# Row stores on SyncE, three scan steps swapped by ScalarE, stacked LoRA rows and a moved weight split in a two-layer sequence kernel

## The chip, the cores and the metric

The kernel runs on one core of a Trainium2 chip. The metric is device time in microseconds (us) of one execution. In the text PE is TensorE's matmul side, PEld its weight loads, DVE is VectorE, ACT is ScalarE, and SP is SyncE, which here only issues transfers.

## What is computed

The input x has 32 batches, 64 channels (heads) and 1024 positions. Two layers are added to it in turn.

```
# layer 1, for each head h: a causal convolution with a kernel made of 64 damped modes
K[h, l] = 2 Re sum_n Ct[h, n] exp(dtA[h, n] * l)
y       = causal_conv(x, K) + x * D[h];   y = 0 from the batch's length on
x       = x + y
# layer 2, for each row of 1024: a dense layer with bias and a low-rank part chosen by batch
h = x @ A[slot(batch)]          # 1024 -> 16
x = x + x @ W.T + b + 2 * (h @ Bm[slot(batch)])
```

## The kernel before

**First layer.** The 1024 positions are cut into ND = 8 blocks of 128. The heads are cut into NG = 8 groups of G = 8. Group 0 is convolved directly, from windows read back out of DRAM (`direct`). For groups 1 to 7 the convolution inside a block is a product with a Toeplitz tile (`toep`, loaded from the DRAM rows `kpad`), and what earlier blocks hand on goes through 64 complex states for each head. Each group takes these stages:

- ACT makes the phases (`turns`, in two halves of four heads), DVE wraps them (`wrap`), ACT takes their sine (`sines`), and DVE makes magnitudes and powers from them (`magnitude`, `powers`, `rotation`).
- PE multiplies (`make_v`, L440), ACT copies (`copy_v`), PE injects x into the states (`inject`, L454), and ACT copies the states out (`copy_u`, L675).
- PE makes the group's convolution rows (`make_k`), ACT takes them to `krow` (`k_rows`) and issues their store to DRAM (L707). SP later loads them as a Toeplitz tile (`load_toep`, L340).
- DVE steps the states through the blocks in a scan. There are four scans, `UNITS = ((1, 2), (3, 4), (5, 6), (7,))`, each with six steps. A step multiplies the state by its real factor, adds, multiplies the swapped halves (real against imaginary) by the cross factor, and adds. In scans 0 and 3 (`scan`) DVE reads the halves crossed over, in two instructions (L990, L991). In scans 1 and 2 (`scan_swapped`) ACT copies the halves over first (`swap`, L686 and L687), and DVE multiplies once (L1016).
- PE makes the outputs (`outputs`, L527 and L532) into two PSUM banks, and ACT takes them back (`take_y`, L722). Group 7 is last and is made in another bank (L508, L513); its second part waits for scan 3.

The functions `beside_a` to `beside_d` hang other DVE work between the steps of the scans.

**Second layer.** W and x are split into a high and a low part, and PE makes three products: high by high (L610), low x by high W (L615), high x by low W (L627). There are 16 tiles of 128 rows, two to a turn of the loop. ACT rounds the high parts (`split_w`, `split_x`), DVE subtracts for the low ones (`low_w`, `low_x`). DVE makes the tiles' input (`make_x1`, and for the first tile `x1_early` and `x1_last`, which use each piece as it comes). The low-rank part: PE makes four partial sums of h for each tile in `psY` (`lora_h`, L594), DVE adds and masks them and writes them in three pieces, high, low, high, under each other in `h_stk` (`stack_h`, eight instructions for each tile), `stack_b` does the like for Bm, and one last matmul of each half (L631) adds them with the bias.

**Order.** The order on every engine is written out by hand, and semaphores hold the data dependencies. Each engine and SP's queue run their list in order, so a wait holds back all that is behind it. `krow` and `toep` have two buffers each, `window` has four. SP issues in this order around the change: rows of group 0, windows 0 to 3, `load_toep(1)`, `load_toep(2)`, `load_x(5)`, windows 4 to 7, `load_x(6)`, `load_x(7)`, `load_toep(3)`, the three parts of W, `load_toep(4)` to `(7)`. Between the last matmul of the first layer and the first of the second stand `WARM_TILE` dummy matmuls (L586).

## Time and profile before

| what | value |
|---|---|
| time, median of 3 runs | 337.46 us (337.3 to 338.7) |
| time of the profiled execution | 339.59 us |
| its span, first to last instruction | 337.8 us |
| what lies around the span | 1.79 us |
| mean granted TensorE clock | 0.995 |

The profiled execution took 2.13 us more than the median of the runs. All times with decimals in the argument are positions in the span of the profiled execution.

### The profile page before, as it was taken

To read this page: it belongs to the slowest core of one execution; us is meant where nothing else is said; L and a number is where in the kernel's file an instruction comes from. 1 tells how busy PE (TensorE), PEld (TensorE's weight loads), DVE (VectorE), ACT (ScalarE), POOL (GpSimd) and SP (SyncE) were. 2 spreads that over 40 slices of the span, in tenths; PEclk is the share of its full clock that TensorE was granted. 3 is DMA by queue.
4 is the path that set the end of the run, shared out by engine and by line. 5 is a ranking of instruction groups with operands and counts; after the bars stand their busy time and mean duration, and the time that the engine had idled before them with its cause. 6 is when DMAs were issued, how large, how long until landed. Compare 5 with 4: busy or idle time off the path is not lost.

```text
span 337.8 us, 5429 instructions
## 1 busy us (share of the span) xinstructions
PE 316.8 (94%) x1806; PEld 263.9 (78%) x1806; DVE 248.9 (74%) x428; ACT 178.1 (53%) x298; POOL 4.6 (1%) x18
## 2 busy tenths in 40 slices
PE   0597999999999998899999999999999999999996
PEld 0496999988898887678778788788788788788784
DVE  6998699898899999799796395495595494594510
ACT  5989777689787884702803604505406307208202
POOL 0400000000000000000000000000000000000000
PEclk9999999999999999799999999999999999999999
DMA  7900899007802261032342152241241331422003
GB/s 225 419 32 5 251 333 406 10 0 262 356 8 64 62 196 56 0 126 62 125 162 87 62 171 78 68 171 71 98 150 62 136 113 71 159 81 106 18 0 124
DMA packets 23383, 42.11 MB, mean 125 GB/s; under 512 B 2616, under 2 KB 14280, under 8 KB 21962
## 3 DMA queue, kind: packets, MB, share of 16 engines
q1 hardware_dynamic: 23138, 41.66, 34.9%
q10 hardware_dynamic: 232, 0.29, 0.2%
q8 instruction: 7, 0.11, 0.1%
q14 instruction: 6, 0.05, 0.0%
HBM read 33.48 MB, written 8.46 MB: 124 GB/s over the span
## 4 chain that ended last, share of the span: by engine, by line
PE 73%; DVE 13%; ACT 8%; issue 3%; DMA 1%; ACTq 0%; DVEq 0%
PE psU L610 18%; PE psU L615 18%; PE psU L627 18%; PE psY L497 4%; PE psV L540 3%; PE psU L454 3%; PE psY L594 2%; PE psU L631 2%; PE psV L440 2%; ACT turn L649 2%; ACT sx L687 1%; ACT x L722 1%; ACT sx L686 1%; DVE w_lo L967 1%; DMA prm<-par 1%
## 5 line engine op out<-in xcount | busy, mean ns | idle before, releaser
L871 ACT ACTIVATE res<-psU 128x512 f32<-128x512 f32 x32 | 18.4, 598 | 126.2 <-PE psU L631 126.1
L610 PE MATMUL psU<-w_hi,xs_hi 128*128 128x512 f32 x256 | 64.0, 403 | 2.4 <-ACT xs_hi L890 2.4
L627 PE MATMUL psU<-w_lo,xs_hi 128*128 128x512 f32 x256 | 64.9, 395 | 0.0
L615 PE MATMUL psU<-w_hi,xs_lo 128*128 128x512 f32 x256 | 64.5, 398 | 0.0
L610 PEld LDWEIGHTS psU<-w_hi,xs_hi 128*128 128x128 f32 x256 | 49.1, 192 | 14.8 <-issue 2.8
L615 PEld LDWEIGHTS psU<-w_hi,xs_lo 128*128 128x128 f32 x256 | 47.5, 188 | 12.5 <-issue 1.6
L627 PEld LDWEIGHTS psU<-w_lo,xs_hi 128*128 128x128 f32 x256 | 48.2, 188 | 11.6
L1250 DVE TENSOR_TENSOR xs_lo<-xt,xs_hi 128x1024 fp32r<-128x1024 f32 x16 | 19.6, 1225 | 23.0 <-ACT xs_hi L852 22.5
L1240 DVE TENSOR_TENSOR zt<-x,mask 128x1024 f32 (+1 forms) x15 | 30.0, 1999 | 1.4 <-DVE xt L1243 1.2
L527 PE MATMUL psY<-x,toep 128*128 128x256 f32 x96 | 29.5, 389 | 1.5 <-ACT x L722 1.5
L649 ACT ACTIVATE turn<-cst,tmp 128x128 int32<-128x128 f32 x64 | 25.9, 481 | 1.5 <-ACT krow L701 1.2
L532 PE MATMUL psY<-st,pows 128*128 128x224 f32 x96 | 26.2, 355 | 0.2
L1260 DVE TENSOR_TENSOR b_stk<-b_raw,b_stk 32x1024 fp32r<-32x1024 f32 x16 | 19.5, 1217 | 7.4 <-ACT b_stk L859 7.1
L454 PE MATMUL psU<-x,vin 128*128 128x224 f32 x112 | 22.6, 355 | 0.6 <-issue 0.6
L540 PE MATMUL psV<-cst 128*128 128x256 f32 x36 | 10.6, 468 | 11.9 <-DVE modes L1061 11.9
L454 PEld LDWEIGHTS psU<-x,vin 128*128 128x128 f32 x112 | 20.8, 190 | 0.9 <-issue 0.8
L532 PEld LDWEIGHTS psY<-st,pows 128*128 128x128 f32 x96 | 18.1, 190 | 3.4 <-DVE st L1018 0.5
L1269 DVE COPY h_sum<-psY 32x128 f32<-32x128 f32 x16 | 4.5, 279 | 22.0 <-PE psY L594 21.7
L527 PEld LDWEIGHTS psY<-x,toep 128*128 128x128 f32 x96 | 17.3, 190 | 3.7 <-ACT x L722 3.1
L1243 DVE TENSOR_TENSOR xt<-xt,zt 128x1024 f32<-128x1024 f32 x15 | 18.4, 1226 | 1.6
L722 ACT ACTIVATE x<-psY 128x512 f32<-128x512 f32 x28 | 16.4, 593 | 5.5 <-PE psY L497 2.8
L540 PEld LDWEIGHTS psV<-cst 128*128 128x128 f32 x36 | 8.6, 242 | 13.5 <-issue 11.9
(150 smaller groups left out, 423.4 us busy)
## 6 DMA issues: line engine op xcount, KB each, us to landing
x<-xT SPq DMA_DIRECT2D x8, 1024.0 KB, 9.4
xt<-xB SPq DMA_DIRECT2D x16, 512.0 KB, 4.2
out<-res SPq DMA_DIRECT2D x32, 256.0 KB, 2.0
window<-kdir SPq DMA_DIRECT2D x8, 512.0 KB, 7.0
toep<-kpad SPq DMA_DIRECT2D x7, 512.0 KB, 3.8
w_raw<-wT SPq DMA_DIRECT2D x1, 2048.0 KB, 7.6
w_raw<-wT SPq DMA_DIRECT2D x2, 1024.0 KB, 10.7
a_raw<-loraA SPq DMA_DIRECT2D x32, 64.0 KB, 1.8
```

What stands on the lines that cost most here:

```text
L454: mm = pe.matmul(psU[:, c, 0:(ND - 1) * B], vin[:, c, :], x[:, q * G + c, 0:(ND - 1) * B], start=True, stop=True)
L527: pe.matmul(psY[:, at % 2, k * 256:(k + 1) * 256], toep[g % 2][:, c, :], x[:, g * G + c, :], start=True, stop=False)
L532: mm = pe.matmul(psY[:, at % 2, k * 256 + B:(k + 1) * 256], pows[PB[g]][:, c, 1:NJ], states(g)[:, c, :, :].rearrange("p d b -> p (d b)"), ...
L540: pe.matmul(psV[:, 0, 0:256], cst[:, C_EYE:C_EYE + P], cst[:, 0:256], start=True, stop=True)
L610: pe.matmul(acc(u, cols), xs_hi[u][:, c, :], w_hi[:, c, cols], start=(c == 0), stop=False)
L615: pe.matmul(acc(u, cols), xs_lo[u][:, c, :], w_hi[:, c, cols], start=False, stop=False)
L627: pe.matmul(acc(u, cols), xs_hi[u][:, c, :], w_lo[:, c, cols], start=False, stop=False)
L649: a = act.activation(turn[gen_at[q] % 3][:, c, :], cst[:, C_J + 1:C_J + NJ], ACT.Identity, bias=cst[:, C_OFF:C_OFF + 1], scale=rate[:, q * ...
L722: act.activation(x[:, g * G + 2 * r:g * G + 2 * r + 2, :], y, ACT.Copy).then_inc(y_taken, 1)
L1240: dve.tensor_tensor(zt[:], z, m, ALU.mult).then_inc(z_masked, 1)
L1250: dve.tensor_tensor(xs_lo[u][:].rearrange("p d f -> p (d f)"), xt[u][:].rearrange("p d b h -> p (d b h)"), xs_hi[u][:].rearrange("p d f -> ...
L1260: dve.tensor_tensor(b_stk[u][64:96, :], b_raw[u][:], b_stk[u][0:32, :].bitcast(F32), ALU.subtract).then_inc(b_ready, 1)
```

## The change

There are four edits.

1. The DRAM store of the rows of groups 1 to 7 leaves ACT's `k_rows` and becomes `store_row` on SP. It is put behind window 3 (rows 1 and 2), behind `load_x(7)` (3 and 4), behind the last part of W (5), and ahead of `load_toep(5)` (6) and `load_toep(7)` (7).
2. Steps 4 to 6 of scan 0 are swapped by ACT. ACT's `sines(5)` goes ahead of the second half of `turns(6)`. DVE's `rotation(6)` and `wrap(6)` go from scan 1 to the end of scan 0. The two scan functions become one.
3. `low_w(2)` goes from the fourth step of scan 3 behind the first part of `x1_early`, and `low_w(0)` from there behind `make_x1(1)`.
4. The two tiles of a turn are stacked at once: `stacks` works on both with instructions of twice the length, writes no separate full-precision copy, leaves the two high pieces to ACT (`round_h`), and has `stack_b` of the second tile ahead of its last instruction.

The core of the diff (declarations and renamings left out):

```diff
         b_stk = [sb(f"b_stk{u}", [KB, L], F32R) for u in range(2)]
-        h_stk = [sb(f"h_stk{u}", [KB, P], F32R) for u in range(2)]
...
-        SWAPPED = (False, True, True, False)
-        STEP_OPS = tuple(4 if s else 5 for s in SWAPPED)
...
+        SWAP_FROM = (4, 1, 1, ND)
+        SCAN = range(1, ND - 1)
+
+        def step_ops(k, d):
+            return 4 if d >= SWAP_FROM[k] else 5
+
+        def scan_at(k, d):
+            return sum(step_ops(j, e) for j in range(k + 1) for e in SCAN if (j, e) < (k, d))
...
-        HS = CG + 4
+        HS = CG + 2
...
                     sp.wait_ge(k_stored[k_at[i // G] % 2], k_kept(i // G))
                 src = bass.AP(tensor=kdir.tensor, offset=i * (Q + L) + 1, ap=[[1, P], [1, L]])
                 sp.dma_start(window[:, i % 4, :], src).then_inc(in_win[i % 4], 16)
+
+            def store_row(q):
+                u = k_at[q] % 2
+                sp.wait_ge(krow_ready, k_at[q] * 3 + 3)
+                if q - ND_DIR > 1:
+                    sp.wait_ge(toep_ready[q % 2], (q - ND_DIR) // 2 * 16)
+                sp.dma_start(kpad[q % 2, :, Q:2 * Q].rearrange("(s k) j -> k s j", s=2),
+                             krow[u][0:P:32]).then_inc(k_stored[u], 16)
 
             def load_toep(q):
...
             for i in range(4):
                 load_window(i)
+            store_row(1)
+            store_row(2)
             load_toep(1)
             load_toep(2)
             load_x(5)
...
                 load_window(i)
             load_x(6)
             load_x(7)
+            store_row(3)
+            store_row(4)
             sp.wait_ge(coef_ready, 4)
             sp.wait_ge(lam_ready, 2)
...
             load_w(1)
             load_w(2)
+            store_row(5)
             load_toep(4)
+            store_row(6)
             load_toep(5)
             load_toep(6)
+            store_row(7)
             load_toep(7)
 
 
...
-                        pe.wait_ge(h_step, t * HS + HS)
+                        pe.wait_ge(h_step, i * HS + HS)
                         pe.wait_ge(b_ready, t + 1)
-                    pe.matmul(acc(u, cols), h_stk[u][:, :], b_stk[u][:, cols],
+                    pe.matmul(acc(u, cols), h_stk[:, u, :], b_stk[u][:, cols],
                               start=False, stop=True).then_inc(out_ready, 1)
...
-                if q >= ND_DIR:
-                    act.wait_ge(krow_ready, k_at[q] * 3 + 3)
-                    if q - ND_DIR > 1:
-                        act.wait_ge(toep_ready[q % 2], (q - ND_DIR) // 2 * 16)
-                    act.dma_start(kpad[q % 2, :, Q:2 * Q].rearrange("(s k) j -> k s j", s=2),
-                                  krow[u][0:P:32]).then_inc(k_stored[u], 16)
...
             take_y(0, 1)
             copy_u(3)
             turns(5, range(4, G))
+            swap(0, 4)
             k_rows(3)
             turns(6, range(0, 4))
+            swap(0, 5)
             take_y(0, 2)
             copy_v(4)
+            sines(5)
+            swap(0, 6)
             turns(6, range(4, G))
-            sines(5)
             take_y(0, 3)
             copy_u(4)
             swap(1, 1)
...
+            def round_h(i):
+
+                act.wait_ge(h_step, i * HS + CG + 1)
+                act.activation(h_stk[0:32, :, :], h_sum[:], ACT.Copy).then_inc(h_hi, 1)
+                act.activation(h_stk[64:96, :, :], h_sum[:], ACT.Copy).then_inc(h_hi, 1)
...
                 t = i * 2
+                round_h(i)
                 for u in range(2):
...
+                for d in SCAN:
+                    done = scan_at(k, d)
+                    swap_made = d >= SWAP_FROM[k]
                     if done:
                         dve.wait_ge(scan_step, done)
                     dve.tensor_tensor(sa[:, 0:n, :], s[:, :, d - 1, :], own, ALU.mult).then_inc(scan_step, 1)
-
-                    dve.tensor_tensor(sx[0:N, 0:n, :], s[N:P, :, d - 1, :], cross[N:P], ALU.mult).then_inc(scan_step, 1)
-                    dve.tensor_tensor(sx[N:P, 0:n, :], s[0:N, :, d - 1, :], cross[0:N], ALU.mult).then_inc(scan_step, 1)
+                    if not swap_made:
+
+                        dve.tensor_tensor(sx[0:N, 0:n, :], s[N:P, :, d - 1, :], cross[N:P], ALU.mult).then_inc(scan_step, 1)
+                        dve.tensor_tensor(sx[N:P, 0:n, :], s[0:N, :, d - 1, :], cross[0:N], ALU.mult).then_inc(scan_step, 1)
                     dve.wait_ge(scan_step, done + 1)
                     dve.tensor_tensor(s[:, :, d, :], s[:, :, d, :], sa[:, 0:n, :], ALU.add).then_inc(scan_step, 1)
                     beside(d, 0)
-                    dve.wait_ge(scan_step, done + 4)
-                    dve.tensor_tensor(s[:, :, d, :], s[:, :, d, :], sx[:, 0:n, :], ALU.add).then_inc(scan_step, 1)
-                    beside(d, 1)
...
+                    if swap_made:
+                        dve.wait_ge(swapped, swaps(k, d))
+                        dve.tensor_tensor(sx[:, 0:n, :], sx[:, 0:n, :], cross, ALU.mult).then_inc(scan_step, 1)
+                        dve.wait_ge(scan_step, done + 3)
+                        dve.tensor_tensor(s[:, :, d, :], s[:, :, d, :], sx[:, 0:n, :], ALU.subtract).then_inc(scan_step, 1)
+                    else:
+                        dve.wait_ge(scan_step, done + 4)
+                        dve.tensor_tensor(s[:, :, d, :], s[:, :, d, :], sx[:, 0:n, :], ALU.add).then_inc(scan_step, 1)
                     beside(d, 1)
...
+                if (d, after) == (6, 1):
+                    rotation(6)
+                    wrap(6)
 
             def beside_b(d, after):
-                if (d, after) == (1, 1):
-                    wrap(6)
-                if (d, after) == (2, 1):
-                    rotation(6)
                 if (d, after) == (3, 0):
...
             def beside_d(d, after):
-                if (d, after) == (4, 0):
-                    low_w(2)
+                pass
...
+            def stacks(t, i):
+
+                dve.wait_ge(h_ready, t + 2)
+                own = cst[0:2 * R, C_BM:C_BM + P].unsqueeze(1).to_broadcast([2 * R, 2, P])
                 h = h_sum[:]
 
-                dve.tensor_copy(h, psY[0:32, u, 0:P]).then_inc(h_step, 1)
+                dve.tensor_copy(h, psY[0:32, :, 0:P]).then_inc(h_step, 1)
                 for k in range(1, CG):
-                    dve.wait_ge(h_step, t * HS + k)
-                    dve.tensor_tensor(h, psY[32 * k:32 * k + 32, u, 0:P], h, ALU.add).then_inc(h_step, 1)
-                dve.wait_ge(h_step, t * HS + CG)
-                dve.tensor_tensor(h_f32[:], h, own, ALU.mult).then_inc(h_step, 1)
-                dve.tensor_tensor(h_stk[u][0:32, :], h, own, ALU.mult).then_inc(h_step, 1)
-                dve.tensor_tensor(h_stk[u][64:96, :], h, own, ALU.mult).then_inc(h_step, 1)
-                dve.wait_ge(h_step, t * HS + CG + 3)
-                dve.tensor_tensor(h_stk[u][32:64, :], h_f32[:], h_stk[u][0:32, :].bitcast(F32),
+                    dve.wait_ge(h_step, i * HS + k)
+                    dve.tensor_tensor(h, psY[32 * k:32 * k + 32, :, 0:P], h, ALU.add).then_inc(h_step, 1)
+                dve.wait_ge(h_step, i * HS + CG)
+                dve.tensor_tensor(h, h, own, ALU.mult).then_inc(h_step, 1)
+                stack_b(t + 1, 1, i)
+                dve.wait_ge(h_step, i * HS + CG + 1)
+                dve.wait_ge(h_hi, i * 2 + 2)
+                dve.tensor_tensor(h_stk[32:64, :, :], h, h_stk[0:32, :, :].bitcast(F32),
                                   ALU.subtract).then_inc(h_step, 1)
 
             x1_early(slice(0, EARLY), 1, 2 + (NG - 1) * YQ)
+            low_w(2)
             low_w(3)
-            low_w(0)
             x1_early(slice(EARLY, LATE), 2, NG * YQ)
             x1_last()
             low_x(0, 0)
             dve.wait_ge(y_taken, 2 + NG * YQ)
             make_x1(1, 1, 0)
+            low_w(0)
             low_x(1, 1)
             for g in (1, 4, 5, 6, 7):
                 low_w(g)
...
             with dve.Fori(0, NT // 2 - 1) as i:
                 t = i * 2
-                pair_first(t, i)
+                stacks(t, i)
                 make_x1(t + 2, 0, i + 1)
...
```

## Rows read from the trace of the kernel before

**Rows 1.** The page's first part: engine, busy us (share of the span), instructions.
```profile
PE 316.8 (94%) x1806; PEld 263.9 (78%) x1806; DVE 248.9 (74%) x428; ACT 178.1 (53%) x298; POOL 4.6 (1%) x18
```
**Rows 2.** Stretches: length, busy us of PE, PEld, DVE, ACT, POOL, clock, DMA share, GB/s.
```profile
137.00:138.00 1.00, 1.00 (x4) 0.81 (x3) 1.00 (x2) 1.00 (x2) 0.00 (x0) 0.50 0.00 0
...
162.80:334.70 171.90, 171.85 (x925) 136.31 (x923) 103.73 (x165) 59.10 (x83) 0.00 (x0) 1.00 0.28 99
```
**Rows 3.** PE in order of time: start, length, work [idle before it and its releaser].
```profile
129.96 3.29 PE L513 MATMUL psU<-st,pows 128*128 128x224 f32 x16
...
136.47 5.54 PE L610 MATMUL psU<-w_hi,xs_hi 128*128 128x512 f32 x16 [2.35 <-ACT xs_hi L890]
```
**Rows 4.** DVE in order of time, from scan 3 to the first two tiles.
```profile
123.79 1.22 DVE L967 TENSOR_TENSOR w_lo<-w_raw,w_hi 128x1024 fp32r<-128x1024 f32 x1
...
129.47 0.42 DVE L996 TENSOR_TENSOR st<-st,sx 128x256 f32<-128x256 f32 x1
...
132.62 2.35 DVE L967 TENSOR_TENSOR w_lo<-w_raw,w_hi 128x1024 fp32r<-128x1024 f32 x2
...
135.76 0.23 DVE L1233 TENSOR_TENSOR xt<-xt,zt 128x64 f32<-128x64 f32 x1
...
141.98 1.23 DVE L1250 TENSOR_TENSOR xs_lo<-xt,xs_hi 128x1024 fp32r<-128x1024 f32 x1 [1.19 <-ACT xs_hi L852]
```
**Rows 5.** DVE in order of time, scans 0 to 2.
```profile
52.78 0.69 DVE L990 TENSOR_TENSOR sx<-st,lam_cross 64x512 f32<-64x512 f32 x1
...
62.15 1.23 DVE L948 TENSOR_TENSOR pows<-pows,turn 128x1024 f32<-128x1024 f32 x1 [1.41 <-ACT turn L656]
...
67.98 0.69 DVE L1011 TENSOR_TENSOR sa<-st,lam_own 128x512 f32<-128x512 f32 x1
...
80.03 1.23 DVE L948 TENSOR_TENSOR pows<-pows,turn 128x1024 f32<-128x1024 f32 x1 [0.86 <-ACT turn L656]
...
90.86 0.69 DVE L1016 TENSOR_TENSOR sx<-sx,lam_cross 128x512 f32<-128x512 f32 x1 [0.97 <-ACT sx L687]
...
112.47 0.69 DVE L1018 TENSOR_TENSOR st<-st,sx 128x512 f32<-128x512 f32 x1
```
**Rows 6.** ACT in order of time, beside scans 0 and 1.
```profile
38.19 0.62 ACTq L707 DMA_DIRECT2D kpad<-krow  x1
...
54.24 0.36 ACT L699 ACTIVATE krow<-psV 128x254 f32<-128x254 f32 x1
...
55.51 1.65 ACT L649 ACTIVATE turn<-cst,tmp 128x128 int32<-128x128 f32 x4 [0.61 <-ACT krow L701]
...
66.67 0.92 ACT L675 ACTIVATE st<-psU 128x896 f32<-128x896 f32 x1 [0.59 <-PE psU L454]
...
90.20 0.63 ACT L687 ACTIVATE sx<-st 64x512 f32<-64x512 f32 x1
```
**Rows 7.** Transfers of windows 3 and 4, issued at 34.2 and 43.1 us: KB, us to landing.
```profile
window<-kdir SPq DMA_DIRECT2D x1, 512.0 KB, 8.1
...
window<-kdir SPq DMA_DIRECT2D x1, 512.0 KB, 8.9
```
**Rows 8.** SP's queue in order of time: start, length, what it issued.
```profile
41.39 1.01 SPq L340 DMA_DIRECT2D toep<-kpad  x2
...
43.14 6.42 SPq L332 DMA_DIRECT2D window<-kdir  x4
```
**Rows 9.** PE in order of time, the matmuls that need window 4 first.
```profile
52.35 4.79 PE L497 MATMUL psY<-x,window 128*128 128x256 f32 x32
```
**Rows 10.** DVE in order of time, the low-rank rows of the first turn.
```profile
150.16 0.28 DVE L1269 COPY h_sum<-psY 32x128 f32<-32x128 f32 x1
...
152.27 0.28 DVE L1278 TENSOR_TENSOR h_stk<-h_f,h_stk 32x128 fp32r<-32x128 f32 x1
```
**Rows 11.** PEld in order of time, the weight load that waits for them.
```profile
155.89 0.19 PEld L631 LDWEIGHTS psU<-b_stk,h_stk 98*128 98x128 f32 x1
```
**Rows 12.** The chain of work that ended last, the second turn's first sixteen matmuls.
```profile
162.82 3.74 PE psU L610 x16
```

More of the change, by code:

```diff
@@ L137, in conv_then_lora @@
         b_stk = [sb(f"b_stk{u}", [KB, L], F32R) for u in range(2)]
-        h_stk = [sb(f"h_stk{u}", [KB, P], F32R) for u in range(2)]
+        h_stk = sb("h_stk", [KB, 2, P], F32R)
         bias_in, bias_hi = scratch[ones_rows, 0, :], scratch[ones_rows, 1, :]
@@ L170, in conv_then_lora @@
         a_f = [sb("a_f0", [P, ND, 2 * R], stack=two), None]
-        h_sum = sb("h_sum", [2 * R, P], stack=two)
-        h_f32 = sb("h_f32", [2 * R, P], stack=two)
+        h_sum = sb("h_sum", [2 * R, 2, P], stack=two)
         xt[1] = sb("xt1", [P, ND, 2, H], stack=two)
@@ L253, in conv_then_lora @@
         h_step = sem("h_step")
+        h_hi = sem("h_hi")
         out_ready = sem("out_ready")
@@ L262, in conv_then_lora @@
         PB = (4, 1, 0, 2, 3, 4, 1, 0)
[L263 to L267 removed]
+        SWAP_FROM = (4, 1, 1, ND)
[4 more added lines that the diff above has]
+            return sum(step_ops(j, e) for j in range(k + 1) for e in SCAN if (j, e) < (k, d))
         def scan_done(g):
[L270 removed]
+            return scan_at(UNIT_OF[g], ND)
         def swaps(k, d):
[L273 removed]
+            return 2 * sum(e >= SWAP_FROM[j] for j in range(k + 1) for e in SCAN if (j, e) <= (k, d))
         GEN = (1, 0, 2, 3, 4, 5, 6, 7)
@@ L977, in scan @@
                 groups = UNITS[k]
-                base, n = scan_base(k), G * len(groups)
+                n = G * len(groups)
                 s = st[:, SLOT[groups[0]] * G:SLOT[groups[0]] * G + n, :, :]
@@ L983, in scan @@
                 dve.wait_ge(u_copied, (groups[-1] - ND_DIR) * 2 + 2)
-                for d in range(1, ND - 1):
-                    done = base + 5 * (d - 1)
+                for d in SCAN:
+                    done = scan_at(k, d)
+                    swap_made = d >= SWAP_FROM[k]
                     if done:
@@ L994, in scan @@
                     beside(d, 0)
-                    dve.wait_ge(scan_step, done + 4)
-                    dve.tensor_tensor(s[:, :, d, :], s[:, :, d, :], sx[:, 0:n, :], ALU.add).then_inc(scan_step, 1)
-                    beside(d, 1)
-            def scan_swapped(k, beside):
-                groups = UNITS[k]
-                base, n = scan_base(k), G * len(groups)
-                s = st[:, SLOT[groups[0]] * G:SLOT[groups[0]] * G + n, :, :]
-                heads = slice(groups[0] * G, groups[0] * G + n)
-                own = lam_own[:, heads].unsqueeze(2).to_broadcast([P, n, B])
-                cross = lam_cross[:, heads].unsqueeze(2).to_broadcast([P, n, B])
-                dve.wait_ge(u_copied, (groups[-1] - ND_DIR) * 2 + 2)
-                for d in range(1, ND - 1):
-                    done = base + 4 * (d - 1)
-                    dve.wait_ge(scan_step, done)
-                    dve.tensor_tensor(sa[:, 0:n, :], s[:, :, d - 1, :], own, ALU.mult).then_inc(scan_step, 1)
-                    dve.wait_ge(scan_step, done + 1)
-                    dve.tensor_tensor(s[:, :, d, :], s[:, :, d, :], sa[:, 0:n, :], ALU.add).then_inc(scan_step, 1)
-                    beside(d, 0)
-                    dve.wait_ge(swapped, swaps(k, d))
-                    dve.tensor_tensor(sx[:, 0:n, :], sx[:, 0:n, :], cross, ALU.mult).then_inc(scan_step, 1)
-                    dve.wait_ge(scan_step, done + 3)
-                    dve.tensor_tensor(s[:, :, d, :], s[:, :, d, :], sx[:, 0:n, :], ALU.subtract).then_inc(scan_step, 1)
+                    if swap_made:
[6 more added lines that the diff above has]
+                        dve.tensor_tensor(s[:, :, d, :], s[:, :, d, :], sx[:, 0:n, :], ALU.add).then_inc(scan_step, 1)
                     beside(d, 1)
@@ L1024, in _ @@
             dve.memset(zero, 0.0).then_inc(zeros_made, 1)
-            for u in range(2):
-                dve.memset(h_stk[u][ones_rows, :].bitcast(F32), 1.0).then_inc(ones_made, 1)
+            dve.memset(h_stk[ones_rows, :, :].bitcast(F32), 1.0).then_inc(ones_made, 1)
             for u in range(NPB):
@@ L1197, in beside_d @@
             def beside_d(d, after):
-                if (d, after) == (4, 0):
-                    low_w(2)
+                pass
             scan(0, beside_a)
-            scan_swapped(1, beside_b)
+            scan(1, beside_b)
             magnitude(7)
             powers(7)
-            scan_swapped(2, beside_c)
+            scan(2, beside_c)
             dve.wait_ge(bias_step, 3)
```

22 lines of the change are left out of this document (6 added, 16 removed).

## The prediction

> **What bounds the kernel now.** I read the page's busy shares first. PE is busy for 94% of the span, DVE for 74% [rows 1]. So the bound is PE, and a change elsewhere pays only where PE waits.
>
> The stretches say where nothing is to be had. From 162.8 to 334.7 us PE is busy for 171.85 of 171.90 us [rows 2]. The loop over the tiles is pure PE time. Work that DVE or ACT saves there is worth nothing, and what they add costs nothing until PE waits.
>
> PE in order of time shows the one long wait that remains behind the warm-up: 2.35 us ahead of the first matmul of the second layer, on the first tile's high part [rows 3]. From there the chain of waits runs backwards through ACT's last rounding, the four small DVE instructions of the first tile, two `low_w` in 2.35 us, and all of scan 3, with DVE busy throughout [rows 4]. So from 115 to 136 us DVE sets the pace. Going further back, DVE has three larger gaps in scans 0 and 1: 1.41 us for the sine of group 5, 0.86 us for that of group 6, and 0.97 us for the swap of step 6 of scan 1 [rows 5]. All three end on ACT. Before 91 us ACT and DVE set the pace in turn.
>
> **The moved weight split.** `low_w(2)` leaves scan 3. It is one instruction of 1.22 us, and two in a row take 2.35 [rows 4], so it frees 1.15 us ahead of the end of scan 3. Behind the scan the first tile's chain had two `low_w` (3 and 0) and has two (2 and 3), so nothing is added there. `low_w(0)` now lies behind `make_x1(1)`, where DVE waited 1.19 us for ACT [rows 4]. It fills that gap at no cost. Without that cover it would delay the low-rank rows by 1.15 us, and they have slack (below). The price on the path is **-1.15 us**. PE allows it: its last matmuls of the first layer start at 129.96 and take 3.29 us, and then it stands idle [rows 3].
>
> **The row stores.** On ACT each cost 0.61 us between the rows and the next instruction [rows 6]. Seven go, 4.3 us of ACT. Where ACT is ahead this is worth nothing. It counts at three places: the rows of group 4 (ahead of `take_y(1, 0)` and the sine of group 6), of group 5 (ahead of the swap of step 5) and of group 6 (ahead of the second swap of scan 2).
>
> SP now waits for these rows. Behind `store_row(1)` and `(2)` stand two Toeplitz loads, which waited for these stores anyway. Behind 3 and 4 stands `load_toep(3)`, which waits for the outputs of group 1, made later than the rows of group 4. Behind 5 and 6 stand Toeplitz loads that wait for outputs of groups 2 and 3, and behind 7 the last one. All of these have 2 us or more to spare.
>
> One place is tight. Window 3 went out at 34.2 and took 8.1 us, so it landed at 42.3 [rows 7]. The rows of group 1 are ready at 38.2 [rows 6], in the middle of this, and the two Toeplitz loads went out at 41.39 [rows 8]. Window 4 went out behind them at 43.14, took 8.9 us, and landed at 52.0 [rows 7, 8]. PE needs it at 52.35 [rows 9]. If the stores have to go behind the windows, they land at 42.3 or later, all that follows is 0.9 to 1.4 us later, and PE waits 0.6 to 1.1 us at 52.35. The bound on the other side is no wait at all. I take 0.6 us, because the store of group 1's rows, on ACT's queue, was itself awaited until 41.39, 3.2 us after the rows, in the same crowd.
>
> The Trainium skill ("DMA: Bandwidth & Descriptors", section "Queues, rings and completion order") says that SP and ACT each own one ring on the same 16 DMA engines, that each engine takes the rings in turn, and that a ring is consumed in order. By that rule the stores lose a lane of their own, and the upper figure, a wait of 1.1 us, would hold. No row of before has a row store on SP's ring behind windows, so it cannot be seen there.
>
> **Scan 0.** In steps 4 to 6 two crossed multiplies of 0.69 us [rows 5] become one: with 0.03 us between instructions, 3 x 0.72 = 2.2 us of DVE saved. ACT gets six copies of 0.63 us [rows 6], 3.9 with the gaps. ACT is free for the first swap only when the phases of group 5 are made, at 54.24 [rows 6], so that swap ends at 55.5. DVE's multiply wanted it at 53.5: a wait of 2 us in step 4. Walking on with the rows' lengths, ACT (swap, rows, half of `turns(6)`, swap, `take_y`, `copy_v(4)`) reaches the sine of group 5 at 60.4 to 60.8, and DVE starts powers(5) at 61.5 to 61.9, against 62.15 [rows 5]. Then steps 5 and 6, `rotation(6)` and `wrap(6)` follow, and scan 1 starts at 68.2 to 68.6, against 67.98 [rows 5]. It could hardly start earlier in any case: it needs the states of group 4, copied by 67.6 [rows 6], a time that PE sets. So scan 0 itself gives nothing. What it gives is that `rotation(6)` and `wrap(6)`, 1.7 us, are no longer inside scan 1.
>
> **Scans 1 and 2.** ACT is the limit up to the sine of group 6. The store of group 4's rows is gone (-0.6), ACT starts 0.35 earlier, and it now waits for DVE's first step (+0.4 to +0.8). So powers(6) starts at 79.6 to 80.2, against 80.03 [rows 5]. From there the store of group 5's rows (-0.6) moves the swaps of steps 5 and 6, and the wait of 0.97 us at 90.86 shrinks [rows 5]: scan 1 ends 0.6 to 1.0 us earlier. In scan 2 the store of group 6's rows takes off another 0.2 to 0.3. Scan 2 ended at 112.47 + 0.69 = 113.16 [rows 5] and should end at 111.9 to 112.3. I take **-1.0 us**. Bounds: nothing, if the late window and the full ACT eat it, and -1.6, if powers(6) starts 0.4 earlier as well.
>
> **The stacked low-rank rows.** Eight instructions of 0.28 us at 32x128 for each tile become six for both at 32x256, and a `stack_b`. No row has 32x256. Below it is 0.28 [rows 10], above it 0.42, the 128x256 form [rows 4]. I take 0.42, the same length on more partitions. With 0.03 between, that is 5 x 0.45 + 1.25 (`stack_b`) + 0.45 = 4.0 us until both tiles are ready (3.1 by the lower bound). ACT's two roundings, about 0.4 us each by the 128x254 form [rows 6], lie beside `stack_b`. Before, the first tile was ready at 152.55, 2.4 us after the start at 150.16 [rows 10]. In the same frame it is now ready at 154.1, 1.6 us later, and PE loads it at 155.89 [rows 11]. So 1.8 us are to spare in the first turn, and more in the later ones. Price: **0**.
>
> **Sum.** -1.15 - 1.0 = -2.15 us. The span 337.8 becomes 335.65, the profiled execution 339.59 becomes 337.4, and the median of the runs, which lay 2.13 us below that execution, goes from 337.46 to **335.3 us**.
>
> **The clock.** Behind PE's idle 2.35 us [rows 3] the clock stands at 0.50, the 1.2 GHz level, at 137 us [rows 2]. The sixteen matmuls there take 5.54 us [rows 3], the same sixteen in the next turn 3.74 [rows 12]. That is 1.8 us. PE's last matmuls of the first layer come earlier as the tile does, so the new gap is 2.1 us. I forecast no change of the clock.
>
> **Rivals.**
>
> - A, only the weight split pays (0.22). The windows are late by more than 1 us, or the fuller ACT is late at the sine of group 6, and scan 2 ends where it did. For it: in my walk ACT has no gap from 67.6 to 90. Against it: the wait of 0.97 us at 90.86 absorbs such lateness. Time: 337.46 - 1.15 = 336.3. The rule of the Trainium skill on rings ("DMA: Bandwidth & Descriptors") leads here.
> - B, the clock stays up (0.09). The shorter gap no longer lets it fall, and 1.8 us come on top: 335.3 - 1.8 = 333.5. Against it: the gap shrinks by 0.3 us only.
> - C, scan 0 waits for ACT in every step (0.07), the slower side. Step 4 waits 2 us by my own walk. If steps 5 and 6 wait as long, scan 0 loses 6.0 - 2.2 and carries 1.7 of moved work: 5.5 us. Scan 1 takes back the 1.7 and 1.8 of waits that end on ACT [rows 5], which leaves 2.0; less 1.15 for the split it is 0.9 slower, 338.3, and 339.4 with the window's wait on top. It decides once scan 1 starts later than 72.6. Against it: in step 5 DVE has a magnitude and in step 6 a rotation to do while ACT swaps.
> - D, the low-rank rows come late in each turn (0.02). They would need 3.4 us of lateness instead of 1.6. At 0.5 us of wait in each of eight turns it is 339.3.
>
> **How the numbers follow.** The forecast has 0.60, with a range of its own from 334.7 (bound -1.6) to 335.9. The range over all cases goes from 333.6 (B) to 337.0 (A, with part of the window's wait left over). A measurement tells 0.5%, 1.7 us, from no change. Faster than 335.77: 0.50 of the forecast's 0.60, 0.02 of A, all of B, 0.61. Slower than 339.15: parts of C and D, 0.05. Between: 0.34.
>
> **What would show it.** Right: scan 3 without a `low_w`, ended at 127.4 to 128; L610 starting at 134.1 to 134.6; DVE waiting about 2 us in step 4 of scan 0; scan 1 starting at 68.2 to 69; the loop without waits of PE. Wrong: powers(6) after 80.5; PE waiting over 1.1 us for a window at 52; scan 2 ending after 113; PE waiting for `h_stk`; the clock at full rate at 137 us.

## The result: 0.5% faster

The kernel after takes 336.81 us, the median of 8 runs (335.98 to 337.40). The kernel before, run beside it, takes 338.88 us, the median of 8 (337.30 to 339.91). The ratio is 0.995 with an interval of 0.9926 to 0.9973. I had forecast 335.3 against 337.46.

The profiled execution of after took 335.98 us, its span is 334.2 us. PE and DVE, from its page (busy us, share of the span, instructions), answer to [rows 1]:

```profile
PE 313.7 (94%) x1806; PEld 263.1 (79%) x1806; DVE 232.0 (69%) x344; ACT 188.0 (56%) x320; POOL 4.6 (1%) x18
```

DVE lost 17 us of work and ACT gained 10. The span became 3.6 us shorter, and PE's own busy time fell by 3.1 although it runs the same 1806 matmuls. That is a first hint at the clock.

**The long wait of PE.** The timeline of PE in after answers to [rows 3]:

```profile
128.11 3.19 PE L531 MATMUL psU<-st,pows 128*128 128x224 f32 x16
131.14 1.03 PE L604 MATMUL psV<-cst 128*128 128x256 f32 x4
134.26 4.00 PE L628 MATMUL psU<-w_hi,xs_hi 128*128 128x512 f32 x16 [2.10 <-ACT xs_hi L911]
138.10 2.03 PE L633 MATMUL psU<-w_hi,xs_lo 128*128 128x512 f32 x8
```

The second layer starts at 134.26 (forecast 134.1 to 134.6; before 136.47), behind a gap of 2.10 us (forecast 2.1). But its first sixteen matmuls take 4.00 us instead of 5.54. The stretches of after show why (start to end, length, busy us of PE, PEld, DVE, ACT and POOL, granted clock, DMA share, GB/s); [rows 2] had a clock of 0.50 there:

```profile
136.00:137.00 1.00, 1.00 (x6) 0.82 (x5) 1.00 (x1) 0.98 (x2) 0.00 (x0) 1.00 0.00 0
137.00:138.00 1.00, 1.00 (x6) 0.82 (x5) 0.90 (x2) 0.12 (x1) 0.00 (x0) 1.00 0.00 0
...
159.00:331.00 172.00, 172.00 (x925) 136.45 (x923) 90.13 (x94) 64.49 (x95) 0.00 (x0) 1.00 0.28 99
```

In this execution the clock stayed at its upper level. The loop behind it is pure PE time, as it was.

**The end of scan 3 and the tile,** DVE's timeline in after, against [rows 4]:

```profile
127.60 1.69 DVE L1223 TENSOR_TENSOR zt<-x,mask 128x896 f32<-128x896 f32 x1
129.40 1.09 DVE L1226 TENSOR_TENSOR xt<-xt,zt 128x896 f32<-128x896 f32 x1
130.41 2.35 DVE L990 TENSOR_TENSOR w_lo<-w_raw,w_hi 128x1024 fp32r<-128x1024 f32 x2
...
133.55 0.23 DVE L1238 TENSOR_TENSOR xt<-xt,zt 128x64 f32<-128x64 f32 x1
134.16 1.22 DVE L1255 TENSOR_TENSOR xs_lo<-xt,xs_hi 128x1024 fp32r<-128x1024 f32 x1 [0.38 <-ACT xs_hi L911]
...
138.57 1.22 DVE L990 TENSOR_TENSOR w_lo<-w_raw,w_hi 128x1024 fp32r<-128x1024 f32 x1
```

Two `low_w` still stand in the tile's chain, none in scan 3, and one at 138.57 fills the former gap of 1.19 us.

**Scans 0 to 2,** DVE in after, against [rows 5]:

```profile
55.37 0.69 DVE L1021 TENSOR_TENSOR sx<-sx,lam_cross 128x512 f32<-128x512 f32 x1 [2.21 <-ACT sx L705]
...
61.43 1.23 DVE L971 TENSOR_TENSOR pows<-pows,turn 128x1024 f32<-128x1024 f32 x1 [0.26 <-ACT turn L674]
...
68.10 0.68 DVE L1011 TENSOR_TENSOR sa<-st,lam_own 128x512 f32<-128x512 f32 x1
...
79.71 1.22 DVE L971 TENSOR_TENSOR pows<-pows,turn 128x1024 f32<-128x1024 f32 x1 [1.20 <-ACT turn L674]
...
111.28 0.69 DVE L1023 TENSOR_TENSOR st<-st,sx 128x512 f32<-128x512 f32 x1
```

Step 4 of scan 0 waits 2.21 us for its swap, powers(5) starts at 61.43, scan 1 at 68.10, powers(6) at 79.71, and scan 2 ends at 111.97 (forecast 111.9 to 112.3). Scan 0 itself began at 37.40, against 37.71 in the profile of before, ahead of everything that the change touches. So positions are compared below **from the start of scan 0**: to the first `w_hi` matmul it is 136.47 - 37.71 = 98.76 us before and 134.26 - 37.40 = 96.86 after. The chain of the change is worth **-1.90 us** (forecast -2.15).

**The row stores,** SP's queue in after (start, length, what it issued), against [rows 8]:

```profile
32.93 1.46 SPq L335 DMA_DIRECT2D window<-kdir  x3
37.88 1.21 SPq L342 DMA_DIRECT2D kpad<-krow  x2
40.69 1.02 SPq L351 DMA_DIRECT2D toep<-kpad  x2
41.75 0.84 SPq L316 DMA_DIRECT2D x<-xT  x1
42.63 6.62 SPq L335 DMA_DIRECT2D window<-kdir  x4
```

Window 3 was issued at 33.9 and took 8.0 us, so it landed at 41.9. The Toeplitz loads, which wait for the row stores to land, went out at 40.69. So two stores of 4 KB, issued 4 us behind window 3 on the same queue, landed ahead of it, within 2.8 us. PE had its window at 52.05 without a wait.

### The profile page after: what moved, and what is told of

Same layout as the page of the kernel before. It is cut to its first block, busy times and chain, and to the rows that moved or that the text cites. A ratio compares the mean times of both kernels' runs of the same rounds, so it can differ in the third digit from the quotient of the medians.

```text
span 334.2 us, 5332 instructions
## 1 busy us (share of the span) xinstructions
PE 313.7 (94%) x1806; PEld 263.1 (79%) x1806; DVE 232.0 (69%) x344; ACT 188.0 (56%) x320; POOL 4.6 (1%) x18
## 4 chain that ended last, share of the span: by engine, by line
PE 69%; DVE 16%; ACT 10%; issue 4%; DMA 1%; DVEq 0%; ACTq 0%
PE psU L633 18%; PE psU L628 18%; PE psU L645 18%; PE psV L558 3%; PE psY L515 3%; PE psY L612 2%; PE psU L649 2%; ACT turn L667 2%; DVE sa L1011 2%; PE psU L472 2%; DVE st L1017 2%; PE psV L458 2%; ACT sx L704 2%; DVE sx L1021 2%; ACT sx L705 1%
## 5 line engine op out<-in xcount | busy, mean ns | idle before, releaser
L628 PE MATMUL psU<-w_hi,xs_hi 128*128 128x512 f32 x256 | 62.4, 395 | 2.1 <-ACT xs_hi L911 2.1
L628 PEld LDWEIGHTS psU<-w_hi,xs_hi 128*128 128x128 f32 x256 | 48.0, 188 | 14.1 <-issue 2.5
L873 ACT ACTIVATE h_stk<-h_sum 32x256 fp32r<-32x256 f32 x8 | 3.3, 418 | 42.2 <-DVE h_sum L1279 42.2
L1274 DVE COPY h_sum<-psY 32x256 f32<-32x256 f32 x8 | 3.3, 412 | 25.4 <-PE psY L612 25.4
```

The source lines that it names most:

```text
L628: pe.matmul(acc(u, cols), xs_hi[u][:, c, :], w_hi[:, c, cols], start=(c == 0), stop=False)
```

## The experiments

Each kernel is told by its difference from before or after. "From scan 0" is the distance explained above, in the profiled execution. The dummies are the matmuls (`WARM_TILE`) with which PE fills part of its gap ahead of the second layer.

### The clock: more dummies in the gap (e1, e2), none (e4)

```
-WARM_TILE = 2
+WARM_TILE = 5      (e1: before; e2: after)
+WARM_TILE = 0      (e4: after)
```

> The kernel before with five dummy matmuls instead of two ahead of the second layer. They take 0.26 us an instruction, two instructions each, so they end at about 134.6 + 1.0 = 135.7, and PE's idle time ahead of L610 falls from 2.35 to about 0.8 us. Theory 1 (the times differ from run to run because the idle time ahead of L610 lets the clock fall for up to 3.4 us in some executions and not in others): the clock stays at full rate in every execution, the runs lie close together at the lower of the two levels of before, near 337.4, and the runs of before near 339.3 have no counterpart. Theory 2 (the spread has another cause, a transfer or the start): the runs still spread over 2 us and the median stays near that of before.

Measured: 337.68 us (337.24 to 338.72, 12 runs), ratio 0.9977 (0.9955 to 1.0). The idle is 1.07 us and the clock stays up in all 12. PE's timeline in e1:

```profile
136.43 4.00 PE L610 MATMUL psU<-w_hi,xs_hi 128*128 128x512 f32 x16 [1.07 <-ACT xs_hi L890]
140.27 2.03 PE L615 MATMUL psU<-w_hi,xs_lo 128*128 128x512 f32 x8
...
145.31 2.96 PE L610 MATMUL psU<-w_hi,xs_hi 128*128 128x512 f32 x12
```

The layer starts where it started before (136.47), and the second tile's matmuls follow after 145.31 - 136.43 = 8.88 us instead of 146.78 - 136.47 = 10.31. The fall costs 1.43 us, not the 1.8 that I took from the length of sixteen matmuls.

The 93 runs of before that stood beside the experiments show what this means for its time: 35 lie at 337.0 to 337.6 us, 58 at 338.4 to 340.5. The lower group has a mean granted clock of 1.0, and all but one of the upper 0.995. My base of 337.46, the median of three runs, came from the lower group, and the profile from the upper one.

> The changed kernel with five dummy matmuls instead of two. Theory 1 of the clock: the runs close up. Against the kernel before with five dummies the difference is then the change's work on the chain alone: the forecast says 2.15 us less, about 335.3 against 337.4. Rival: with the clock up, PE reaches the low-rank rows 1.5 us sooner, finds only some 0.3 us of slack there, and loses part of the gain in some executions; then the difference is 1.0 to 1.6 us.

Measured: 336.15 us (335.77 to 336.91, 8 runs), ratio 0.9929 (0.9901 to 0.9957); from scan 0 96.91. With the clock up in both kernels the change is worth 98.77 - 96.91 = 1.86 us in the profiles and 337.68 - 336.15 = 1.53 in the medians. The rest lies ahead of scan 0, whose start varies by a microsecond between executions of one kernel.

> The changed kernel with no dummy matmuls, so that PE stands idle for about 3.1 us instead of 2.1 ahead of the second layer. Theory 1 of the clock: the clock falls in nearly every execution, for 1.5 to 1.8 us more than the kernel with five dummies. Theory 2: same time as the changed kernel.

Measured: 336.63 us (336.07 to 338.92, 12 runs), idle 2.98 us. The clock fell (0.995) in 4 of 12, less often than in before, which idles 2.35 us. So the length of the idle alone does not decide. (Two expectations below count 1 of these 12; the clocks say 4, as three of the four runs also started early and so were not long.)

### The weight split undone (e3)

```
             def beside_d(d, after):
-                pass
+                if (d, after) == (4, 0):
+                    low_w(2)
...
-            low_w(2)
             low_w(3)
+            low_w(0)
```

> The changed kernel, five dummies, with the weight split put back: low_w(2) in scan 3, low_w(3) and low_w(0) behind the first part of x1_early. Forecast: scan 3 ends 1.15 us later and so does L610, so 1.15 us over the changed kernel with five dummies. Rival: PE was to wait elsewhere (the low-rank rows), and it costs less than 0.6 us.

Measured, with 5 dummies: 337.38 us (336.83 to 337.97, 12 runs); from scan 0 97.96. Edit 3 is worth 97.96 - 96.91 = 1.05 us (forecast 1.15). The two pairs without dummies further below give 97.88 - 96.96 = 0.92 and 98.74 - 97.75 = 0.99. PE shows it too, in the timeline of e3:

```profile
128.62 3.29 PE L531 MATMUL psU<-st,pows 128*128 128x224 f32 x16 [0.49 <-DVE st L1026]
131.75 2.32 PE L604 MATMUL psV<-cst 128*128 128x256 f32 x10
135.15 1.19 PE L628 MATMUL psU<-w_hi,xs_hi 128*128 128x512 f32 x4 [1.08 <-ACT xs_hi L911]
```

With `low_w(2)` in it, the scan is late for the last products of the first layer as well, by 0.49 us.

### The row stores and scan 0 apart (e5, e6, e7)

```
e5: row stores issued by ScalarE again, behind the rows:
+                if q >= ND_DIR:
+                    act.wait_ge(krow_ready, k_at[q] * 3 + 3)
...
+                    act.dma_start(kpad[q % 2, :, Q:2 * Q]...
e6: scan 0 on DVE alone again:
-        SWAP_FROM = (4, 1, 1, ND)
+        SWAP_FROM = (ND, 1, 1, ND)
-            swap(0, 4)
-            swap(0, 5)
...
-            swap(0, 6)
e7: both
```

> The changed kernel with five dummies, the row stores back on ACT. Read from the start of scan 0, so that the opening is left out: the changed kernel ends 296.85 us behind it, the kernel before with dummies 298.64. Forecast: ACT loses 0.61 us seven times and is the limit up to the sine of group 6 and at the swaps, so scan 2 ends 0.8 to 1.2 us later and so does all. Rival (rings): the stores on ACT land sooner behind windows 0 to 3, and the Toeplitz loads 1 and 2 go out earlier than with SP's stores. The other way round if ACT's issue is the slow part: in the changed kernel they went out at 40.69, before at 41.39.

> The changed kernel with five dummies, scan 0 swapped by DVE as before, sines(5) behind turns(6), rotation(6) and wrap(6) back in scan 1. Forecast: scan 0 itself gives nothing, what it gives is 1.7 us of work out of scan 1, and with ACT the limit up to the sine of group 6 that counts for little: 0 to 0.5 us over the changed kernel. Rival: scan 0's swaps only load ACT in the stretch where it is the limit, and without them the kernel is 0.2 to 0.6 us faster.

> The changed kernel with five dummies, both the row stores and scan 0 as before; only the weight split and the stacked low-rank rows remain. If the stacked rows are worth nothing and the weight split 1.06 us (split back against the changed kernel), it ends 0.75 us over the changed kernel, read from the start of scan 0: 297.6. If the two edits help each other, each alone undone costs less than this.

| kernel (5 dummies) | row stores | scan 0 swapped | median us (runs) | from scan 0 |
|---|---|---|---|---|
| e1 (before) | ACT | no | 337.68 (12) | 98.77 |
| e7 | ACT | no | 337.40 (10) | 97.76 |
| e6 | SP | no | 335.83 (6) | 96.47 |
| e2 (after) | SP | steps 4 to 6 | 336.15 (8) | 96.91 |
| e5 | ACT | steps 4 to 6 | 337.79 (10) | 99.30 |

Before (e1) also lacks edits 3 and 4, which e7 has: 98.77 - 97.76 = 1.01 us between them, the weight split again. e7 and e6 differ in the row stores alone: 97.76 - 96.47 = **1.29 us** (1.57 by the medians). e6 and e2 differ in edit 2 alone: 96.91 - 96.47 = **+0.44 us**. This small term rests on the traces. The four profiled executions with edit 2 (after, e2, e4, e8) have 96.86 to 96.96, the two without it (e6, and e10 below) 96.47 each. The medians do not show it cleanly, as starts differ: 336.15 for e2 against 335.83 for e6, but e8, which ran beside e6 and has edit 2, came to 335.75. So edit 2 costs time on this path. The waits of DVE in e6 and in e2 show where; e6 first:

```profile
61.62 1.23 DVE L968 TENSOR_TENSOR pows<-pows,turn 128x1024 f32<-128x1024 f32 x1 [1.42 <-ACT turn L674]
...
67.45 0.69 DVE L1008 TENSOR_TENSOR sa<-st,lam_own 128x512 f32<-128x512 f32 x1
...
79.08 1.23 DVE L968 TENSOR_TENSOR pows<-pows,turn 128x1024 f32<-128x1024 f32 x1 [0.70 <-ACT turn L674]
...
89.32 0.69 DVE L1018 TENSOR_TENSOR sx<-sx,lam_cross 128x512 f32<-128x512 f32 x1 [0.40 <-ACT sx L705]
```

and e2:

```profile
55.11 0.69 DVE L1021 TENSOR_TENSOR sx<-sx,lam_cross 128x512 f32<-128x512 f32 x1 [2.20 <-ACT sx L705]
...
61.18 1.23 DVE L971 TENSOR_TENSOR pows<-pows,turn 128x1024 f32<-128x1024 f32 x1 [0.26 <-ACT turn L674]
...
65.50 0.69 DVE L1023 TENSOR_TENSOR st<-st,sx 128x512 f32<-128x512 f32 x1
66.11 1.22 DVE L978 TENSOR_TENSOR rot<-cst,coef 128x1024 f32<-128x1024 f32 x1
67.24 0.69 DVE L954 TENSOR_SCALAR turn<-turn 128x1024 int32<-128x1024 int32 x1
67.84 0.69 DVE L1011 TENSOR_TENSOR sa<-st,lam_own 128x512 f32<-128x512 f32 x1
...
79.46 1.23 DVE L971 TENSOR_TENSOR pows<-pows,turn 128x1024 f32<-128x1024 f32 x1 [1.21 <-ACT turn L674]
```

Both wait for ACT at powers(6). From scan 0 it starts at 79.08 - 37.18 = 41.90 in e6 and at 79.46 - 37.15 = 42.31 in e2. The sine of group 6 comes 0.41 us later, and DVE only waits longer for it. The cause is not that ACT is too full with its six extra copies. ACT in e6, at the second swap of scan 1:

```profile
70.23 0.63 ACT L704 ACTIVATE sx<-st 64x512 f32<-64x512 f32 x1 [0.31 <-DVE st L1020]
```

and in e2, from the copy of group 4's states on:

```profile
66.11 0.92 ACT L693 ACTIVATE st<-psU 128x896 f32<-128x896 f32 x1 [0.60 <-PE psU L472]
...
70.62 0.63 ACT L704 ACTIVATE sx<-st 64x512 f32<-64x512 f32 x1 [1.09 <-DVE st L1023]
```

In e2 ACT stands idle for 1.09 us there and waits for DVE's first step of scan 1. That step is late because `rotation(6)` and `wrap(6)`, which edit 2 moved ahead of it, keep DVE busy until scan 1 starts at 67.84, while the states were copied at 67.03. From the second swap to powers(6) both kernels then take the same, 79.08 - 70.23 = 8.85 and 79.46 - 70.62 = 8.84 us. So the swaps did bring scan 0's own last step to an end sooner (66.19 in e2; in e6 only at 67.35), and the DVE work moved in behind it spent that, and more. The 0.41 us are carried to the end: scan 2 ends 74.16 us after scan 0's start in e6 and 74.59 in e2. No kernel was run with the swaps but with `rotation(6)` and `wrap(6)` left inside scan 1, so what the swaps alone are worth stays open.

In e5 PE waited 1.52 us for a late window at 53.48 in the profiled execution. So its 99.30 says little of the size. By the medians the stores on ACT cost 1.57 us without the swaps; beside them it is 337.79 - 336.15 = 1.64 against e2, and 2.04 against e8, which ran in the same group. Whether edits 1 and 2 help each other is not shown.

### The stacked rows undone (e8)

```
-        h_stk = sb("h_stk", [KB, 2, P], F32R)
+        h_stk = [sb(f"h_stk{u}", [KB, P], F32R) for u in range(2)]
... (stack_h and pair_first of before)
```

> The changed kernel with five dummies, the low-rank rows stacked tile by tile as before. Forecast: no difference at all in the time, 296.85 us from the start of scan 0, since PE waits for h_stk in neither; the first tile's rows are ready 1.4 us sooner than in the changed kernel, the second tile's 0.9 us later. Rival: the changed kernel has only 0.3 us of slack at the first L649, and with the clock up some executions wait there; then this kernel is a little faster in some runs.

Measured: 335.75 us (335.52 to 336.55, 5 runs); from scan 0 96.87 against 96.91, and to the end of the span 296.72 against 296.85. So edit 4 is worth nothing within 0.1 us on this path; the medians of e8 and e2 differ by 0.4, but come from different groups of runs with different starts. In after the rows of both tiles are ready at 151.93, and PE loads them at 152.24, without a wait. DVE's timeline in after, against [rows 10]:

```profile
148.02 0.41 DVE L1274 COPY h_sum<-psY 32x256 f32<-32x256 f32 x1
148.47 1.33 DVE L1277 TENSOR_TENSOR h_sum<-psY,h_sum 32x256 f32<-32x256 f32 x3
149.83 0.41 DVE L1279 TENSOR_TENSOR h_sum<-h_sum,cst 32x256 f32<-32x256 f32 x1
150.28 1.22 DVE L1265 TENSOR_TENSOR b_stk<-b_raw,b_stk 32x1024 fp32r<-32x1024 f32 x1
151.52 0.41 DVE L1283 TENSOR_TENSOR h_stk<-h_sum,h_stk 32x256 fp32r<-32x256 f32 x1
```

The form of 32x256 takes 0.41 us (I took 0.42). The slack is 0.3 us where I had 1.8. With the clock up, PE needs the rows 152.24 - 134.26 = 17.98 us after its first `w_hi` matmul, and 155.89 - 136.47 = 19.42 us before [rows 3, 11].

### A better version (e9, e10, e11, e15)

e9 is e6 with one `low_w` instead of two in the tile's chain, ACT's takes ahead of its rounding, and the stacked matmuls behind all low products. e10 is e6 with 16 opening dummies instead of 18. e11 is both. e15 puts the first half's stacked matmul behind four products of the second half, and has 4 dummies in the gap.

```
e9:
+            for r in range(YQ - 2):
+                take_y(NG - 1, r)
             split_first(slice(0, EARLY), 1)
-            for r in range(YQ - 2):
-                take_y(NG - 1, r)
...
             low_w(2)
-            low_w(3)
...
             make_x1(1, 1, 0)
-            low_w(0)
+            low_w(3)
             low_x(1, 1)
+            low_w(0)
e10:
-WARM = 18
+WARM = 16
e15, in by_w_lo:
+                        if half == 1 and c == 1:
+                            pe.wait_ge(h_step, i * HS + HS)
+                            pe.wait_ge(b_ready, t + 1)
+                            pe.matmul(acc(u, halves[0]), h_stk[:, u, :], ...
```

> The kernel of e6 (after, five dummies, scan 0 on DVE alone) with the first tile's chain shortened: ScalarE takes group 7's first two output pieces ahead of rounding the tile, only one low_w stands between the tile's pieces on DVE, the other two stand behind, and PE does both halves of the low-part products ahead of the stacked low-rank matmuls. If the end of scan 3 plus DVE's chain of the first tile sets the start of the second layer, as the forecast says, one low_w less (1.15 to 1.2 us) moves it: first w_hi matmul 95.3 to 95.6 us behind scan 0's start (e6: 96.47), median 334.6 to 334.9. Rival: PE itself is now the limit, since its last products of the first layer end at most 1 us earlier; then 95.9 or more and 335.3 or above. Second rival: the split parts come late for the low products and PE waits inside the first turn; then the first matmul is early and the end is not.

Measured: 334.68 us (334.44 to 335.43, 6 runs), ratio 0.9903; from scan 0 132.18 - 36.84 = 95.34, 1.13 less than e6 and as expected for one `low_w` less. DVE's chain was the limit. Now PE has no idle at all there: its dummies end as the tile is ready. But from the first `w_hi` matmul to the end it is 332.5 - 132.18 = 200.32 us, 0.47 more than in e6 (333.5 - 133.65 = 199.85). PE's last matmuls in e9 are both halves' stacked ones together, so ACT evicts them one after the other:

```profile
325.70 2.73 PE L645 MATMUL psU<-w_lo,xs_hi 128*128 128x512 f32 x11
...
328.27 0.62 PE L649 MATMUL psU<-b_stk,h_stk 98*128 98x512 f32 x2
328.71 1.08 ACT L889 ACTIVATE res<-psU 128x512 f32<-128x512 f32 x2 [3.11 <-PE psU L649]
```

> The kernel of e6 with 16 opening dummy matmuls instead of 18. The opening dummies ended at 21.5 to 22.6 us in the executions so far while DVE had the powers ready at about 21.5, and the start of scan 0 moved with them (37.15 to 37.98). If PE's dummies set that start, scan 0 starts 0 to 0.6 us earlier, at 36.7 to 37.2, the median is 335.2 to 335.6 and the runs spread less. Rival: the powers or the toeplitz and window loads set it, and nothing moves (335.8, within 0.3). Second rival: the clock is lower at the end of the shorter opening and the first real matmuls are slower: scan 0 starts later, 336 to 336.5.

Measured: 335.30 us (335.03 to 335.50, 6 runs), 0.53 less than e6, and the spread fell from 1.2 to 0.5 us. Scan 0 starts at 36.83. With 18 dummies the profiled executions start it between 36.84 (e9) and 37.98 (e7). So the opening dummies set that start in the later ones, and 16 make the early start the usual one.

> e9 and e10 in one kernel. If the two are independent, as the forecast's chain says (one at the start, one at the end of the first layer), the gains add: 334.2 to 334.6, first w_hi matmul at 132.0 to 132.6. If one of them was worth nothing, the time is that of the other.

Measured: 334.58 us (334.29 to 334.83, 6 runs), ratio 0.9892. Two of e9's six runs lie at 335.4 and none of these; beyond that there is no further gain: e9's profiled execution had an early opening already (36.84).

> e11 with the first half's stacked matmul behind the fourth product of the second half instead of behind all of them, and four dummies in PE's gap instead of five. In e11 the loop took 0.43 us longer from the first w_hi matmul to the end than in e6, because both halves of the last tile came ready together. If that is the drain alone, the loop is again 199.9 us long and the median is 334.1 to 334.2. Rival: the low-rank rows are late for the earlier matmul in the first turn and PE waits there 0.2 to 0.5 us: 334.4 to 334.6, no gain. Second rival: four dummies leave an idle in which the clock falls: 335.5 to 336.

Measured: **334.22 us** (334.19 to 334.40, 6 runs), ratio 0.9869 (0.9836 to 0.9902), and 0.8% below after's 336.81. The loop is 332.3 - 132.41 = 199.89 us long again. It is the fastest kernel of this study, and has no swap in scan 0.

### What makes the clock fall (e12, e13, e14)

None has dummies in the gap. e12 is before, e13 is after with edit 3 undone, e14 is before with edit 3 alone.

> The kernel before with no dummy matmul in PE's gap ahead of the second layer (before has 2, e1 had 5). Its gap grows from 2.35 to about 3.3 us. If the length of the idle stretch decides whether the clock falls, it falls in all or nearly all executions: all at 339.0 to 340.5, none near 337.4. If, as in e4 (after without dummies, 2.98 us idle, one long execution of 12), something else decides, such as where the stretch begins or what PE did before it, the executions stay split or lie mostly at 337.2 to 337.7, and the drop of before is tied to its two dummies standing alone in the gap. Forecast: the share of long executions is at least that of before (2 of 3), because a longer idle at the same place can only help it fall; rival 1 in 3.

> After, no dummies in PE's gap, edit 3 undone. The tile comes about 1 us later than in e4, at 135.9 to 136.2, and PE's last products of the first layer about 0.5 to 1 us later, so the idle is again about 3 us, at nearly the place of e12. Without a fall of the clock the time is e4's 336.6 + 1.05 = 337.7; with it 339.1. If the place of the idle decides whether the clock falls, it falls in most executions, as in e12 (11 of 12): median 338.9 to 339.4. If it is the state of the kernel after, whatever its tile's place, the clock falls as seldom as in e4 (1 of 12): median 337.5 to 337.9. Forecast: place, 6 in 10.

> Before, no dummies in PE's gap, and edit 3 alone of the change. The tile comes 1.05 to 1.15 us earlier than in e12 and PE's idle starts up to 1 us earlier. If the place decides, the gap is at about 132 to 135 as in e4 and the clock falls seldom: 336.3 to 336.8 in most executions, so edit 3 would be worth 2.5 us on e12 (339.01), 1.1 of it its own. If not, the clock falls as in e12 and the time is 339.01 - 1.1 = 337.9.

| kernel | PE idle, us | length | its end from scan 0 | median us | clock fell in |
|---|---|---|---|---|---|
| e4 | 131.92 to 134.90 | 2.98 | 96.96 | 336.63 | 4 of 12 |
| e14 | 132.28 to 134.80 | 2.52 | 97.75 | 337.91 | 9 of 11 |
| e13 | 131.76 to 134.99 | 3.23 | 97.88 | 338.23 | 11 of 11 |
| e12 | 132.45 to 135.67 | 3.22 | 98.74 | 339.01 | 11 of 12 |

The profile's stretches in e14, with half the clock behind 2.52 us of idle:

```profile
135.00:136.00 1.00, 1.00 (x3) 0.78 (x3) 1.00 (x2) 1.00 (x3) 0.00 (x0) 0.50 0.00 0
```

and in e4, at full clock behind 2.98:

```profile
135.00:136.00 1.00, 1.00 (x5) 0.82 (x6) 1.00 (x2) 1.00 (x3) 0.00 (x0) 1.00 0.00 0
```

Undoing edit 3 in after brings the falls back (e13), as the theory of the place wanted. Edit 3 alone in before (e14) was to take them away, and did so in 2 of 11 only, although its idle is the shortest of the four. These shares compare only roughly: e13 and e14 ran in another group than e4 and e12, and that of before itself went from 11 of 23 to 17 of 22 between groups. The falls go with how late the idle ends, counted from scan 0, and not with its length alone. With two dummies before has an idle of 2.35 us that ends at 98.76 (57 of 93 fell), and after one of 2.10 that ends at 96.86 (3 of 8). Within one kernel it goes with the execution: in after, the three runs that fell have spans of 335.2 to 335.5; less 1.43 these are the earliest starts of its eight, while in before all but one of the 36 runs that stayed up have the earliest starts (spans of 335.2 to 335.8; less 1.43, those that fell have 335.4 to 337.2). The traces add where the clock falls. In before it falls only when the matmuls run again, 0.2 us behind the end of the idle at 136.47:

```profile
136.50:136.60 0.10, 0.10 (x1) 0.10 (x2) 0.10 (x1) 0.10 (x1) 0.00 (x0) 1.00 0.00 0
136.60:136.70 0.10, 0.10 (x1) 0.10 (x2) 0.10 (x1) 0.10 (x1) 0.00 (x0) 0.88 0.00 0
136.70:136.80 0.10, 0.10 (x1) 0.09 (x1) 0.10 (x1) 0.10 (x2) 0.00 (x0) 0.50 0.00 0
```

In e14 it falls at 135.0, 0.2 us behind the end as well, in e12 at 135.4 and in e13 at 134.85, both still within the idle. That points to moments which do not move with the kernel's own shift. It is not shown; the cause stays open. What is shown is the remedy: in the eleven kernels with 4 or 5 dummies and 1.1 us of idle or less, none of 87 runs had a mean clock of 0.995.

## Why the prediction was right or wrong

- **The weight split**, -1.15: measured -1.05 (e3), 0.92 and 0.99 in the other pairs. The mechanism was right, the size a little high.
- **The row stores and scans 1 and 2**, -1.0 for all: scan 2 ends 75.45 us after scan 0's start before (113.16 - 37.71) and 74.57 after, -0.88. But this is two terms: the row stores give -1.29 (e7, e6), and edit 2 takes 0.44 back (e2, e6).
- **Scan 0**, 0: wrong by +0.44. The wait of 2.21 us and the start of scan 1 (68.10) came as walked, but "it could hardly start earlier in any case", for the states, was wrong. In after the states are copied at 67.28, and `rotation(6)` and `wrap(6)` hold scan 1 up for 0.8 us more. ACT then waits 1.08 us for DVE's first step, at 70.87, inside the stretch in which my walk gave it no gap (rival A), and the sine of group 6 is late with that step. I had this wait, +0.4 to +0.8, but set it off against the row stores in the next term instead of booking it to edit 2.
- **The late window**, 0.6 us of wait: none. The stores were not held behind the windows. I had applied a half of what the Trainium skill says ("DMA: Bandwidth & Descriptors", section "Queues, rings and completion order"): a ring is consumed in order, which gave a wait of 1.1 us. The same section says that one transfer is spread over several rings, and that completion is not first in, first out for one issuing engine. This trace agrees with that half: the stores landed by 40.69 and window 3 at 41.9.
- **The stacked rows**, 0: right (e8), with 0.3 us of slack where I had 1.8.
- **The step that failed is the last one of the sum**, "the median of the runs, which lay 2.13 us below that execution, goes from 337.46 to 335.3". The profiled execution had the fall of the clock and a late start in it (1.43 + 0.7), the median of three had neither. I took one for the other, and "I forecast no change of the clock" cannot hold for both. The lowest level of before, with the clock up, was 337.2 to 337.5, and that of after is 335.98 to 336.3, about -1.2. It is less than the chain's 1.9 because the starts differ, by an estimate from the spans and the distances in the profiles: scan 0 began at 36.8 to 37.1 in before's lowest runs and at 37.4 to 37.6 in after's, whose early starters are the ones that fell. The typical execution was 338.88, and its counterpart is 336.81, -2.07: of that 1.5 to 1.9 is the chain, and the remainder, a few tenths, is in keeping with a clock that fell in 3 of 8 runs of after against, by their times, 5 of 8 of before. That this -2.07 is so near to the -2.15 of the forecast is in part luck, since the fall of the clock and the starts are in it. The forecast put the whole chain on the lowest level, and so came out 1.5 us below the measured median.
- **Rivals.** A (only the split) is out: e6 and e7 show the stores to be the larger part. B (the clock stays up) came half true, in 5 of 8 runs, at 1.43 us instead of 1.8. (Its time is 333.5; the 333.6 of the range is a slip.) In C the wait of step 4 was there, steps 5 and 6 did not wait, yet the sign for edit 2 was C's, by another path. D did not happen.

## What to carry to other kernels

Before a forecast is made against a median, see whether the profiled execution and the runs belong to one level; two levels 1.5 us apart hide a change of 2 us. When two engines wait for each other in turn, look for the instruction that the other one waits for next, and put nothing ahead of it. Here 1.7 us of DVE's side work, moved ahead of the first step of a scan, made ACT wait, and the delay came back to DVE at the next sine. A gap of PE that cannot be closed is worth filling to within a microsecond. No run here shows what a filler costs that ends behind the data.

## What the runs showed of the hardware

- The clock fell behind an idle of 2.35 us in 57 of 93 runs, behind 2.98 us in 4 of 12 and behind 2.52 us in 9 of 11. A fall costs 1.43 us. In two traces it began 0.2 us after the matmuls had started again.
- Two stores of 4 KB on SP's queue, 4 us behind the last of four windows of 512 KB, landed within 2.8 us, while that window took 8.0 and the eight windows 4.2 to 9.6.
- Sixteen opening dummies instead of eighteen took 0.5 us off the median. In e10 an instruction of them lasts 0.76 us at first and 0.38 later, although the stretches give a clock of 1.00 throughout. So a mean clock of 1.0 says nothing of the opening.
